# Half of the last addition moves from GpSimd to VectorE, and every engine's order is made anew

**Trace summary.** How to read it: one execution, slowest core, us unless ns; L and a number is a source line. 1 busy time by engine, 2 the same in 40 slices (tenths; PEclk the granted TensorE clock), 3 DMA queues, 4 the chain that set the end, 5 groups by cost and what they waited for, 6 DMA issues and landing times. The chain is left out here.

```text
span 525.5 us, 10972 instructions
## 1 busy us (share of the span) xinstructions
PE 404.5 (77%) x4544; PEld 214.6 (41%) x4544; DVE 434.1 (83%) x394; ACT 317.1 (60%) x374; POOL 195.8 (37%) x78
## 2 busy tenths in 40 slices
PE   0326687998888889889898979897888798867630
PEld 0112244545445454545453535453544354534300
DVE  0616567799979999999999999999998979893753
ACT  4242638686848585858675867776675756553230
POOL 5000000135333535453545344453525333437265
PEclk9968799999899999999998999999998989986665
DMA  8888798979698999799988989898989675604044
GB/s 233 203 154 194 127 221 140 217 147 237 113 220 222 217 243 222 212 201 248 200 241 181 272 174 274 183 260 164 279 169 253 115 204 99 166 1 122 1 124 122
DMA packets 26835, 96.89 MB, mean 184 GB/s; under 512 B 8616, under 2 KB 9008, under 8 KB 26784
## 3 DMA queue, kind: packets, MB, share of 16 engines
q1 hardware_dynamic: 26784, 96.18, 80.1%
HBM read 27.82 MB, written 25.69 MB: 102 GB/s over the span
## 5 line engine op out<-in xcount | busy, mean ns | idle before, releaser
L1011 PE MATMUL cv<-planes,wl 64*64 64x385 f16 (+3 forms) x2304 | 184.5, 346 | 58.5 <-DMA planes<-pkbuf 28.1
L425 POOL TENSOR_TENSOR res<-res,xin 128x1568 f32<-128x1568 f32 x32 | 113.3, 3540 | 168.2 <-DVE res L869 168.2
L1011 PEld LDWEIGHTS cv<-planes,wl 64*64 64x64 f16 (+1 forms) x2304 | 90.7, 109 | 152.4 <-issue 88.3
L417 POOL TENSOR_TENSOR half<-band 128x784 f32<-128x784 f32 x32 | 75.0, 2362 | 155.6 <-ACT band L484 155.6
L795 DVE SCALAR_TENSOR_TENSOR xin<-cv,scale,xin 128x784 f32<-128x784 f32 x96 | 97.7, 1027 | 35.4 <-PE cv L1031 35.2
L474 ACT ACTIVATE qb<-cv 128x784 f16<-128x784 f32 x96 | 78.9, 822 | 77.5 <-PE cv L1011 77.5
L806 DVE SCALAR_TENSOR_TENSOR xin<-qb,bscale,xin 128x1568 f32<-128x1568 f16 x48 | 101.7, 2119 | 6.1 <-ACT qb L474 3.2
L869 DVE SCALAR_TENSOR_TENSOR res<-half,obias 128x784 f32<-128x784 f32 x64 | 81.7, 1303 | 0.2
L484 ACT ACTIVATE band<-lb,bias,inv 128x784 f32<-128x784 f32 x64 | 62.5, 1001 | 8.4 <-PE lb L1144 8.4
L1091 PE MATMUL lb<-xin,wf 64*64 64x392 f32 x512 | 54.1, 564 | 17.0 <-DVE xin L817 17.0
L817 DVE SCALAR_TENSOR_TENSOR xin<-neg,calpha,xin 128x1568 f32<-128x1568 f32 x32 | 62.3, 1946 | 5.2 <-ACT neg L521 5.2
(11 more groups left out here) (84 smaller groups left out, 324.1 us busy)
## 6 DMA issues: line engine op xcount, KB each, us to landing
out<-res SPq DMA_DIRECT2D x64, 392.0 KB, 7.3
xin<-in_x SPq DMA_DIRECT2D x30, 784.0 KB, 10.2
planes<-pkbuf SPq DMA_DIRECT2D x64, 217.0 KB, 7.4
planes<-planes SPq DMA_DIRECT2D x32, 434.0 KB, 4.3
planes<-pkbuf SPq DMA_DIRECT2D x128, 54.1 KB, 5.5
planes<-planes SPq DMA_DIRECT2D x32, 106.6 KB, 2.8
planes<-planes SPq DMA_DIRECT2D x32, 102.7 KB, 2.8
xin<-in_x SPq DMA_DIRECT2D x4, 392.0 KB, 5.8
```

The source lines that it names most:

```text
L417: nc.gpsimd.tensor_tensor(to, band[:, :, 2 * j, :].rearrange(rows, w=W2), band[:, :, 2 * j + 1, :].rearrange(rows, w=W2), (ALU.add, ALU.su ...
L425: nc.gpsimd.tensor_tensor(res[:, im, :], res[:, im, :], xin[:, l % SLOTS, im, :], ALU.add) \
L1011: return nc.tensor.matmul(cv[f * C:(f + 1) * C, t, 0:TN].rearrange("p (r w) -> p r w", w=W)[:, :, a:b], wl[rows, v, k, :], pl[rows, row:ro ...
```

**Timings so far.**

- median of 3 runs: 527.73 us (527.47 to 530.9)
- profiled execution: 527.28 us, span 525.5 us
- VectorE (DVE) busy: 434.1 us, 83% of the span
- TensorE (PE) busy: 404.5 us, 77%
- ScalarE (ACT) busy: 317.1 us, 60%
- GpSimd (POOL) busy: 195.8 us, 37%; its 32 additions 113.3 us, 3540 ns each, its 32 butterflies 75.0 us, 2362 ns each
- share of the 16 DMA engines' time: 80.1%
- addition out of PSUM on VectorE (`add_a`, 96): 1027 ns each
- addition out of SBUF (`add_b`, 48); PReLU (32): 2119 ns; 1946 ns
- second butterflies (64); first butterflies (32), both on VectorE: 1303 ns; 992 ns
- mean granted clock of TensorE: 0.926

**Task.**

```python
# x: (32, 64, 56, 56) f32, 32 images of 64 channels
s  = conv3x3(sign(x+b0), W0) + conv3x3(shift4(sign(x+b0), 1), W1) + conv3x3(shift4(sign(x+b0), 3), W2)   # W = scale * sign(w)
x  = prelu(bn(s) + x + bias1) + bias2                       # the x of the second half
wav = concat(haar_dwt(x))                                   # 4 bands of 28 x 28
fused = relu(bn1(conv1x1(wav, fusion_w)))
spa = sigmoid(conv7x7(mean_c(fused), max_c(fused))) * fused
ch  = sigmoid(mlp(mean_hw(spa)) + mlp(max_hw(spa))) * spa
out = haar_idwt(relu(bn2(conv1x1(ch, proj_w)))) + x
```

**Patch.** The addition of x to the first image of each pair (`add_identity(l, 0)`) leaves GpSimd and becomes a VectorE instruction, between the two second butterflies of the other image. GpSimd keeps the addition of the second image and its two first butterflies per pair. The lists of all five engines are reordered. VectorE alternates `add_b` with `add_a`, starts a pair's `add_b` three steps later, and has `add_b(p+1,0)` right behind the last second butterfly. TensorE puts `correct` behind its own `conv` where the two came as pairs, and moves `fusion`, `transposes` and `project`. ScalarE separates the two `signs` of a pair and moves `negative`, `bands` and `keep_pixels`. SyncE loads one pair further ahead, takes the column shifts of variant 2 ahead of those of variant 1, and splits the two stores. The steady loops of SyncE and TensorE are shown after the change only; heads and tails follow the same pattern and are left out.

```diff
+            for p in range(4, PAIRS - 2):
+                row_shifts(p, 1)
                 store(p - 4, 1)
-                column_shifts(p, 1)
-                column_shifts(p, 2)
-                row_shifts(p, 1)
                 row_shifts(p, 2)
                 upper(p, 1)
+                upper(p, 2)
+                load(p + 2)
+                base_plane(p + 1)
+                column_shifts(p + 1, 2)
+                store(p - 3, 0)
+                column_shifts(p + 1, 1)
...
-            first_stage(0, 0, 0)
-            first_stage(0, 0, 1)
-            for p in range(0, PAIRS - 1):
-                add_identity(p, 0)
+            for p in range(0, PAIRS):
+                first_stage(p, 0, 0)
+                first_stage(p, 0, 1)
                 add_identity(p, 1)
-                first_stage(p + 1, 0, 0)
-                first_stage(p + 1, 0, 1)
-            add_identity(PAIRS - 1, 0)
-            add_identity(PAIRS - 1, 1)
...
             for p in range(2, PAIRS - 2):
+                channel_map(p - 2)
+                fuse(p - 1)
+                quotients(p, 4)
+                signs(p + 2, 0)
+                bands(p - 2, 0)
+                keep_pixels(p - 1)
                 bands(p - 2, 1)
-                keep_pixels(p - 1)
+                quotients(p, 5)
+                bands(p - 2, 2)
+                signs(p + 2, 1)
+                quotients(p + 1, 0)
+                bands(p - 2, 3)
+                spatial_map(p - 1)
                 negative(p, 0)
-                bands(p - 2, 2)
-                bands(p - 2, 3)
-                quotients(p + 1, 0)
-                spatial_map(p - 1)
+                quotients(p + 1, 1)
+                channel_sums(p - 1)
                 negative(p, 1)
-                quotients(p + 1, 1)
-                signs(p + 2, 0)
-                signs(p + 2, 1)
-                channel_sums(p - 1)
                 weight_signs(p + 2)
+                quotients(p + 1, 2)
                 hidden(p - 1)
-                quotients(p + 1, 2)
                 quotients(p + 1, 3)
-                channel_map(p - 1)
-                fuse(p)
-                quotients(p + 1, 4)
-                bands(p - 1, 0)
-                quotients(p + 1, 5)
...
+            def add_identity(l, i):
+                im = ORDER[i]
+                dve.wait_ge(s_fly, 4 * l + 2 * i + 2)
+                nc.vector.tensor_tensor(res[:, im, :], res[:, im, :], xin[:, l % SLOTS, im, :], ALU.add) \
+                  .then_inc(s_out[im], 1)
...
-            for p in range(3, PAIRS - 1):
-                first_stage(p - 3, 1, 0)
-                weight_pixels(p - 2)
-                first_stage(p - 3, 1, 1)
-                prelu(p - 1, 1)
-                second_stage(p - 3, 0, 0)
-                second_stage(p - 3, 0, 1)
-                add_a(p, 0)
-                channel_maxima(p - 2)
-                add_a(p, 1)
-                second_stage(p - 3, 1, 0)
-                pack(p + 1)
-                second_stage(p - 3, 1, 1)
-                pack_edges(p + 1)
-                add_a(p, 2)
-                add_a(p, 3)
-                add_b(p, 0)
-                add_b(p, 1)
+            for p in range(2, PAIRS - 2):
                 add_b(p, 2)
-                add_a(p, 4)
-                over_channels(p - 1)
-                add_a(p, 5)
+                add_a(p + 1, 0)
+                weight_pixels(p - 1)
                 prelu(p, 0)
+                first_stage(p - 2, 1, 0)
+                channel_maxima(p - 1)
+                add_a(p + 1, 1)
+                first_stage(p - 2, 1, 1)
+                prelu(p, 1)
+                pack(p + 2)
+                second_stage(p - 2, 0, 0)
+                pack_edges(p + 2)
+                second_stage(p - 2, 0, 1)
+                add_a(p + 1, 2)
+                second_stage(p - 2, 1, 0)
+                add_identity(p - 2, 0)
+                second_stage(p - 2, 1, 1)
+                add_b(p + 1, 0)
+                add_a(p + 1, 3)
+                add_a(p + 1, 4)
+                over_channels(p)
+                add_b(p + 1, 1)
+                add_a(p + 1, 5)
...
+            for p in range(3, PAIRS):
                 conv(p, 0)
+                project(p - 3, 3)
                 spatial(p - 2)
+                correct(p, 0)
                 conv(p, 1)
-                correct(p, 0)
                 back(p - 2)
                 correct(p, 1)
-                fusion(p - 1)
                 conv(p, 2)
                 hidden_layer(p - 2)
                 conv(p, 3)
                 correct(p, 2)
                 channel_layer(p - 2)
+                fusion(p - 1)
                 correct(p, 3)
                 conv(p, 4)
                 project(p - 2, 0)
-                conv(p, 5)
-                project(p - 2, 1)
                 transposes(p - 1)
                 correct(p, 4)
+                project(p - 2, 1)
+                conv(p, 5)
+                project(p - 2, 2)
                 correct(p, 5)
-                project(p - 2, 2)
-                project(p - 2, 3)
```

More of the change, by code:

```diff
@@ L332, in _ @@
             load(1)
+            column_shifts(0, 2)
             column_shifts(0, 1)
-            column_shifts(0, 2)
             row_shifts(0, 1)
@@ L341, in _ @@
             base_plane(1)
+            column_shifts(1, 2)
             column_shifts(1, 1)
-            column_shifts(1, 2)
             row_shifts(1, 1)
@@ L349, in _ @@
             base_plane(2)
+            column_shifts(2, 2)
             column_shifts(2, 1)
-            column_shifts(2, 2)
             row_shifts(2, 1)
@@ L357, in _ @@
             base_plane(3)
+            column_shifts(3, 2)
             column_shifts(3, 1)
-            column_shifts(3, 2)
             row_shifts(3, 1)
@@ L362, in _ @@
             upper(3, 1)
[L364 to L368, removed]
+            upper(3, 2)
+            load(5)
+            base_plane(4)
+            column_shifts(4, 2)
+            store(0, 0)
+            column_shifts(4, 1)
+            for p in range(4, PAIRS - 2):
+                row_shifts(p, 1)
                 store(p - 4, 1)
-                column_shifts(p, 1)
-                column_shifts(p, 2)
-                row_shifts(p, 1)
                 row_shifts(p, 2)
                 upper(p, 1)
+                upper(p, 2)
[4 more added lines that the diff above has]
+                column_shifts(p + 1, 1)
+            row_shifts(PAIRS - 2, 1)
+            store(PAIRS - 6, 1)
+            row_shifts(PAIRS - 2, 2)
+            upper(PAIRS - 2, 1)
             upper(PAIRS - 2, 2)
             base_plane(PAIRS - 1)
+            column_shifts(PAIRS - 1, 2)
             store(PAIRS - 5, 0)
+            column_shifts(PAIRS - 1, 1)
+            row_shifts(PAIRS - 1, 1)
             store(PAIRS - 5, 1)
-            column_shifts(PAIRS - 1, 1)
-            column_shifts(PAIRS - 1, 2)
-            row_shifts(PAIRS - 1, 1)
             row_shifts(PAIRS - 1, 2)
@@ L577, in _ @@
             quotients(0, 4)
+            signs(2, 0)
             quotients(0, 5)
+            signs(2, 1)
+            quotients(1, 0)
             negative(0, 0)
-            quotients(1, 0)
+            quotients(1, 1)
             negative(0, 1)
-            quotients(1, 1)
-            signs(2, 0)
-            signs(2, 1)
             weight_signs(2)
@@ L589, in _ @@
             quotients(1, 4)
+            signs(3, 0)
+            keep_pixels(0)
             quotients(1, 5)
-            keep_pixels(0)
-            negative(1, 0)
+            signs(3, 1)
             quotients(2, 0)
             spatial_map(0)
+            negative(1, 0)
+            quotients(2, 1)
+            channel_sums(0)
             negative(1, 1)
[L596 to L599, removed]
             weight_signs(3)
+            quotients(2, 2)
@@ L601, in _ @@
             hidden(0)
-            quotients(2, 2)
             quotients(2, 3)
[L604 to L608, removed]
-            for p in range(2, PAIRS - 2):
-                bands(p - 2, 1)
-                keep_pixels(p - 1)
+            for p in range(2, PAIRS - 2):
+                channel_map(p - 2)
[4 more added lines that the diff above has]
+                keep_pixels(p - 1)
+                bands(p - 2, 1)
+                quotients(p, 5)
[4 more added lines that the diff above has]
+                spatial_map(p - 1)
@@ L626, in _ @@
                 quotients(p + 1, 3)
-                channel_map(p - 1)
-                fuse(p)
-                quotients(p + 1, 4)
-                bands(p - 1, 0)
-                quotients(p + 1, 5)
-            bands(PAIRS - 4, 1)
-            keep_pixels(PAIRS - 3)
-            negative(PAIRS - 2, 0)
[L636 to L640, removed]
+            channel_map(PAIRS - 4)
@@ L641, in _ @@
+            fuse(PAIRS - 3)
+            quotients(PAIRS - 2, 4)
+            bands(PAIRS - 4, 0)
+            keep_pixels(PAIRS - 3)
+            bands(PAIRS - 4, 1)
+            quotients(PAIRS - 2, 5)
```

(151 more changed lines are left out.)

**Estimate beforehand.** The prediction took VectorE to bound the steady part. From 527.7 us it added 7 us for twelve pairs and subtracted 2 us for the tail, giving about 533 us, 518 to 547 in 8 of 10 cases.

**After the run.** Change in run time: +5.0%.

The changed kernel takes 552.42 us (median of 4 runs, 550.51 to 554.29) against 527.6 us (526.25 to 530.9) for the kernel before on the same chip: a ratio of 1.0505, 95% interval 1.0447 to 1.0563. The profiled execution has a span of 550.4 us. Some runs of a kernel fall into a slower state, and ratios compare only the others, on one chip, so a ratio can differ a little from the quotient of two medians.

A forecast was written before the change was run, and what follows sets the result against it.

The forecast's parts named there:

- The direction: Whole kernel: slower by over 1%, chance 0.45; within 1% had 0.28, faster by over 1% had 0.27.
- 0.6 us more per pair: Steady part: net loss counted for each of twelve pairs, +7 us in all.
- VectorE's own work: Steady part: VectorE's work without blocking or idling, estimated 24.3 us per pair, becoming 26.1 with the added addition.
- GpSimd's addition and butterflies block VectorE: New order, per pair: GpSimd's addition blocks VectorE for 0.6 us, each of its two butterflies for 0.8.
- half of the loss vanish in waits that were there already: Steady part: of 1.2 us more per pair, some falls into existing waits for planes and quotients; 0.6 us counted.
- the new lists add no wait: Steady part: about 28.3 us per pair from VectorE's work and blocking, with no term for waits from reordered lists.
- The gain of 2 us at the end: Tail: one GpSimd addition less on its chain, gaining about 2 us.
- The way to the other side: Steady part: GpSimd's work lies wholly beside unblocked steps, a pair takes 26.1 us, the kernel 512 us.

**Why the prediction was wrong.**

**The direction was right, as the likeliest of three; the size and what bounds the kernel were not.** I forecast 533 us, 518 to 547, with VectorE setting the pace and 0.6 us more per pair; measured were 552.4 against 527.6, with 1.8 us more per pair (29.2 instead of 27.4), and VectorE idle for 3.0 of the 29.2.

**VectorE's own work was right.** I had estimated 26.1 us per pair with the added addition; the changed kernel's VectorE is busy for 288.0 / 11 = 26.2 us per pair. Some luck is in it: I had read 1.4 us as blocked and 1.4 as idle in a pair of 27.1 before the change. Over eleven pairs of 27.4 the idle time was 1.2, and the blocked time an estimated 2.0, from the mean lengths of `add_b`, second butterflies and PReLUs in that stretch (2200, 1209 and 1966 ns) against unblocked ones (1840, 1028 and 1844 ns).

**The step that failed is what stands beside that work.** I had GpSimd's addition and butterflies block VectorE for about 2.2 us per pair, had half of the loss vanish in waits that were there already, and had the new lists add no wait. None of this happened. The first error alone would have made the forecast too slow; the last, 3.0 us of waiting per pair put at nothing, made it too fast. The blocking nearly went: second butterflies fell from 1303 to 1029 ns, and GpSimd's instructions grew instead, from 3540 to 4775 ns for an addition and from 2362 to 3239 for a butterfly. In their new places they come while a VectorE instruction with two SBUF operands is running, and take longer by about what is left of it. In the timeline `add_b`, VectorE's addition with both operands in SBUF, runs from 275.80 to 277.65 us, and GpSimd's addition, begun at 275.97, takes 5.07 us where it took 3.52 when it came first. The Trainium skill's page "SBUF — State Buffer", section "Who interferes with whom", says that a VectorE instruction with two SBUF inputs contends with a GpSimd instruction that reads SBUF, and that the order of issue decides which of them is blocked; this trace agrees with it, 1.55 us of the addition being such a wait. I had counted which instructions meet, and not which would be first.

**What the change really cost is waiting, and I had not priced it.** I priced VectorE and GpSimd and took the new lists of TensorE, ScalarE and SyncE as neutral, without a reason. VectorE is busy for 288 us in eleven pairs before and after, and idle for 33.2 us instead of 12.7. So the main cause of the slowdown is the new order of the engines, not the addition: with the new orders and both additions on GpSimd the kernel took 554.8 us, 6.3% more than the kernel before on that chip, and with the addition on VectorE in the old orders 534.5 us, 2.3% more; the whole change costs 5.0%.

**How the order loses it.** TensorE waits 2.9 us per pair for the planes of variant 1 (29.3 us between 145 and 420 us, before 8.5), runs the third convolution step behind this wait in 3.29 us instead of 1.83, with its granted clock at 0.92 instead of 0.98 in the mean over eleven pairs, and its corrections reach VectorE late (28.8 us of waits for them in that stretch, before 6.0). This is a round: a late third step makes VectorE's next pack late, and a late pack makes SyncE's transfers late, two pairs on. From a third step to the first transfer of the pair two further on it is 34.0 us in the mean, through TensorE's and VectorE's lists, and from there to that pair's third step 24.6 us, through the transfers; before the change 31.2 and 23.0. With four of a pair's some 28 transfers left out, and every computing engine's instructions as they were, the second part fell to 22.8 us and the kernel took 537.9 us: 2.9% over the kernel before on its chip (interval 2.0 to 3.9%) instead of 5.0%. That shows the round through the transfer queue as a limit, worth about half of the loss. Three other orders of the queue did not win it: with the planes of variant 1 ahead of those of variant 2 581.6 us (x came up to 5.4 us late, in part because SyncE then waited for landings itself), with two swaps in the queue that bring these planes earlier 553.4 us (x 2.7 us late at most), with the load moved up as well 561.6 us (the planes of variant 2 late by 4.5 us). SyncE's new list alone, in the old orders, cost nothing beyond the addition (536.1 us, 1.4%).

**What stays open.** Which entries of the computing engines' lists are to blame for the other part was read from the traces and tested by no run. TensorE needs 22.0 us from a third step to the next pair's first correction (264.80 to 286.82), almost without a gap, and VectorE takes that correction as soon as it is there; before the change it needed 19.3 us (282.14 to 301.39), and the correction lay ready for 4.2 us. In these 22.0 us now lie the fusion's 3.0 us and a third step of 3.1 us instead of 1.8; the next pair's second step (1.8 us) left them. Before, the fusion's 3 to 4.6 us of TensorE work lay in the time in which the planes were built; after the change TensorE stands idle there. The fusion can't be put back alone without waiting for a PReLU that VectorE's new list also runs later, and that was not run. ScalarE's first sign function, moved 7 us later, gave no gain (557.5 us). With four transfers less TensorE still waits 20.3 us for planes between 145 and 420 us, with the part of the round through the engines at 33.4 us.

**The gain of 2 us at the end did not come.** From the end of the eleven pairs to the end of the span it is 63.7 us before and 64.7 after.

**The way to the other side** had GpSimd's work wholly beside steps that it doesn't block, and 512 us (its own terms, 1.0 us for twelve pairs and 2 us at the end, give about 513). VectorE was unblocked nearly as it had it, but because GpSimd was made to wait; the time went into the round.

**What to carry to other kernels.**

When a change rewrites the lists of all engines, price each list's waits and not only the busiest engine's work: an engine that is unblocked waits for the next slowest round, here one through TensorE's list, VectorE's pack and some 28 transfers in one queue. Look in the trace before for work that fills another engine's unavoidable wait, as the fusion did, and ask what will fill it after the move. In a queue that is served in order, a transfer made earlier makes another later, or makes the queue wait for a landing; of four changes to the queue under the new lists only the one with fewer transfers gained. A second queue was not tried.

**What was not expected of the hardware.**

Where both have two operands in SBUF, VectorE and GpSimd take turns, and where a GpSimd instruction stands decides which of them pays: in the old orders VectorE's second butterflies paid 1303 - 1029 = 274 ns each, in the new ones GpSimd's additions paid 1.2 us each, and VectorE's busy time hardly grew with sixteen additions of 1785 ns more.

TensorE's waits were paid twice: the matmuls behind a wait of 3.89 us took 3.29 us instead of 1.83, 1.8 times as long, at a granted clock of 0.50 in that stretch, the lower of the clock's two levels (1.2 GHz instead of 2.4), and the mean granted clock over eleven pairs fell from 0.98 to 0.92 with the same number of matmuls.

Some 28 transfers of one pair hold SyncE's queue for 25.5 us of a 29.2 us pair (270.43 to the end of the load at 295.92), 0.9 us each in the mean, so their number and order bear on how early a plane can be there. Whether their issue or their bytes set this pace was not separated: between 145 and 420 us the 16 DMA engines were busy for 0.91 of the time.
